# The streamed units at a row pitch of 9216 B in HBM, in a preactivation, quantization and 1x1 convolution kernel on 8 cores

## The diff under test

`others` is declared with rows of 2304 float32 (9216 B), of which the first 2048 (8192 B) hold data; the host fills them so and leaves the other 1024 B of each row zero. The kernel loads `[:, 0:UNIT]` of each unit. The number, order and size of the DMAs, the rows in them and the SBUF side stay as they are. A unit's 128 rows thus span 1,178,624 B from the first to the last byte read in place of 1,048,576 B. `own` and `out` stay without gaps.

```diff
+PITCH = UNIT + 256
...
             for item in items:
-                source = own[item[1], item[2]] if item[0] == "own" else others[item[1]]
+                source = own[item[1], item[2]] if item[0] == "own" else others[item[1]][:, 0:UNIT]
                 wait_emptied(item)
                 sp.dma_start(held(item), source).then_inc(load_of(item)[0], 16)
...
-    others = nc.dram_tensor("others", [rest * units_of, P, UNIT], F32, kind="ExternalInput").ap()
+    others = nc.dram_tensor("others", [rest * units_of, P, PITCH], F32, kind="ExternalInput").ap()
...
-        others = np.concatenate([x[:first], x[last:]], axis=0).reshape(-1, P, UNIT)
+
+        others = np.zeros(((batches - mine) * units_of, P, PITCH), x.dtype)
+        others[:, :, :UNIT] = np.concatenate([x[:first], x[last:]], axis=0).reshape(-1, P, UNIT)
```

## The program it belongs to

```python
def _gn(v, G=32, eps=1e-5):
    g = v.reshape(B_, G, C_ // G, H_, W_)
    m = jnp.mean(g, axis=(2, 3, 4), keepdims=True)
    s = jnp.var(g, axis=(2, 3, 4), keepdims=True)
    return ((g - m) / jnp.sqrt(s + eps)).reshape(v.shape)

def _act_quant(x):
    xc = jnp.clip(x, -8.0, 8.0)
    s = jnp.maximum(jnp.max(jnp.abs(xc)), EPS) / QMAX      # EPS = 1e-8, QMAX = 127
    x_int = jnp.clip(jnp.round(xc / s), -QMAX, QMAX)
    return xc + (x_int * s - xc)

def _weight_quant(w):
    s = jnp.maximum(jnp.mean(jnp.abs(w), axis=(1, 2, 3), keepdims=True), EPS)
    return w + (jnp.clip(jnp.round(w / s), -1.0, 1.0) * s - w)

x = x + conv_1x1(_act_quant(_gn(x)), _weight_quant(weight))
```

## The kernel as it stood

| what | value |
|---|---|
| time, median of 3 runs | 955.48 us (953.23 to 958.63) |
| the profiled execution's own time | 956.92 us |
| its span on the slowest core (core 7) | 955.4 us |
| spans of the 8 cores | 947.5 to 955.4 us |
| busy: PE, DVE, ACT, POOL | 638.3, 756.3, 719.1, 641.5 us |
| queue q1 of the DMA engines | 43776 packets, 314.59 MB, 98.3% of 16 engines' span |
| HBM | 281.05 MB read, 33.55 MB written |

### One profiled run, no edit

One profiled execution on the slowest core, in us unless ns is written; L12 is line 12 of the kernel. 1 busy time (PEld: TensorE's weight loads), 2 busy tenths in 40 slices (PEclk: granted clock), 3 DMA queues, 4 the chain that ended last, 5 costly groups with the idle time before them and its releaser, 6 DMA issues.

```text
span 955.4 us, 9594 instructions; the slowest of 8 cores (947.5 to 955.4 us)
## 1 busy us (share of the span) xinstructions
PE 638.3 (67%) x2185; PEld 365.5 (38%) x2185; DVE 756.3 (79%) x469; ACT 719.1 (75%) x1040; POOL 641.5 (67%) x527
## 2 busy tenths in 40 slices
PE   3767667767767676767676777667676677366660
PEld 2444444444444444444444444444444444100000
DVE  2878877787887787887777778989888889899990
ACT  2978777887878778778878877778787788588860
POOL 4877778787777877777878787778778778100000
PEclk9999999999999999999999999999999999655555
DMA  8999999999999999999999999999999998999998
GB/s 267 335 332 335 336 329 338 341 339 333 339 338 337 336 336 336 334 334 338 341 335 334 337 336 337 333 335 334 341 337 331 324 315 280 300 280 337 346 352 319
DMA packets 43989, 315.22 MB, mean 330 GB/s; under 512 B 5024, under 2 KB 5024, under 8 KB 6048
## 3 DMA queue, kind: packets, MB, share of 16 engines
q1 hardware_dynamic: 43776, 314.59, 98.3%
q10 hardware_dynamic: 160, 0.03, 0.0%
HBM read 281.05 MB, written 33.55 MB: 329 GB/s over the span
## 4 chain that ended last, share of the span: by engine, by line
DMA 34%; SPq 32%; DVE 14%; issue 7%; ACT 3%; PE 3%; POOL 3%; DVEq 0%; ACTq 0%; POOLq 0%
SPq L294 31%; DMA slots<-others 29%; DVE slots L562 7%; DMA slots<-own 6%; DVE levels L509 4%; POOL slots L350 3%; PE product L594 3%; ACT slots L400 2%; DVE levels L553 1%; ACT levels L418 1%; DVE stats L525 1%; ACT product L397 0%; PE product L620 0%; DVE stats L471 0%; DVE levels L493 0%
## 5 line engine op out<-in xcount | busy, mean ns | idle before, releaser
L350 POOL TENSOR_TENSOR slots<-slots 128x512 f32<-128x512 f32 x512 | 639.7, 1271 | 173.1 <-DMA slots<-others 131.8
L594 PE MATMUL product<-slots,levels 128*128 128x256 f32 x2048 | 571.0, 404 | 229.5 <-POOL slots L350 194.6
L509 DVE TENSOR_REDUCE levels<-slots 128x1 f32<-128x2048 f32 x224 | 508.6, 2283 | 159.6 <-ACT slots L400 158.5
L594 PEld LDWEIGHTS product<-slots,levels 128*128 128x128 f32 x2048 | 355.0, 192 | 445.1 <-issue 415.4
L400 ACT ACTIVATE slots<-slots,levels 128x2048 f32<-128x2048 f32 x224 | 448.5, 2002 | 21.3 <-ACT product L397 0.7
L397 ACT ACTIVATE product<-product 128x256 f32<-128x256 f32 x224 | 82.4, 368 | 150.1 <-PE product L594 148.2
L525 DVE TENSOR_REDUCE stats<-slots 128x1 f32<-128x2048 f32 x64 | 145.5, 2276 | 0.0
L418 ACT ACTIVATE levels<-slots,stats 128x1024 int16<-128x1024 f32 (+1 forms) x66 | 79.4, 1213 | 18.5 <-PE product L620 17.3
L620 PE MATMUL product<-levels,w_lhsT 128*128 128x512 bf16 x128 | 65.0, 608 | 37.4 <-DVE levels L553 37.3
L562 DVE SCALAR_TENSOR_TENSOR slots<-product,stats,slots 128x1024 f32<-128x1024 f32 (+1 forms) x66 | 82.1, 1244 | 1.3 <-PE product L620 0.9
L372 ACT ACTIVATE product<-slots,stats 128x2048 f32<-128x2048 f32 x32 | 62.5, 1954 | 0.5 <-ACT product L381 0.2
(11 more groups left out here) (61 smaller groups left out, 21.3 us busy)
## 6 DMA issues: line engine op xcount, KB each, us to landing
slots<-others SPq DMA_DIRECT2D x224, 1024.0 KB, 34.0
slots<-own SPq DMA_DIRECT2D x44, 1024.0 KB, 33.1
out<-slots SPq DMA_DIRECT2D x28, 1024.0 KB, 25.2
out<-slots SPq DMA_DIRECT2D x8, 512.0 KB, 5.3
slots<-weight ACTq DMA_DIRECT2D x2, 16.0 KB, 8.6
```

The costliest lines, as they stand in the source:

```text
L350: pool.tensor_tensor(folded[i % 2][:, to:to + ADDED], held(item)[:, a:a + ADDED], held(item)[:, b:b + ADDED], ALU.add).then_inc(pair_folde ...
L509: nc.vector.tensor_reduce(peaks[:, OWN_BATCHES + n:OWN_BATCHES + n + 1], held(item), AX_X, ALU.max).then_inc(reduced, 1)
L594: mm = pe.matmul(to, sums, folded[i % 2][:, at:at + FOLD], start=opens and at == 0, stop=closes and at + FOLD == PAIRS * ADDED)
```

## A guess before measuring

The prediction took the stream to bound the kernel, with DMA engines always busy at 336 GB/s. Its sum was 955.5 + 0 us, taken as 957 us with a small lean to slower, range 939 to 980 us.

## Timing with the edit

Change in run time: -0.26%.

| what | before | changed |
|---|---|---|
| median of 20 runs each | 956.99 us (953.23 to 960.08) | 954.28 us (952.23 to 956.82) |
| ratio, 95% interval | | 0.9974 (0.9963 to 0.9986) |
| the profiled execution's own time and span | 956.92, 955.4 us | 954.39, 952.9 us |
| spans of the 8 cores | 947.5 to 955.4 us | 945.4 to 952.9 us |

The changed kernel is faster by 0.26%, 2.7 us, a difference that is clear of noise and inside the 0.5% that counts as no change. The instructions, packets and bytes are the same ones in both traces.

A forecast was written before the change was run, and what follows sets the result against it.

The forecast's parts named there:

- the compute engines have room: From 20 to 400 us VectorE, ScalarE and GpSimd are each busy for about 0.8; a rate up to a fifth higher fits.
- SyncE's 122.6 us of waiting: In the stream SyncE waits for emptied slots; the queue covers it, as a load takes 34.0 us from issue to landing.
- the only term: In the stream, the rate at which memory serves rows with gaps of 1024 B between them; put at 0 us.
- the lean to slower: In the stream, a padded unit touches 1.12 times the address range for the same bytes: 957 us taken over 955.5.
- the case of a slower kernel: Wider range costs the stream rate: 326 GB/s instead of 336, 21 us more, kernel 977 us; chance of slower 0.30.
- The other rival: In the stream, 16 engines conflict at power-of-two distances now; padded, 343 GB/s, 685 us, kernel 941 us; chance of faster 0.24.

## Looking back

### Why the prediction was right on the mechanism and wrong on its lean

**The main cause of the outcome, that nearly nothing changed.** The kernel's stream is bound by the bytes that the DMA path brings from memory, and the pitch of the rows does not alter that rate. The loads up to the end of the stream by themselves, with no engine computing, took 908.95 us at a pitch of 8192 B and 908.70 us at 9216 B, in both at 335 to 337 GB/s on the slowest core, and the whole kernel, before and changed, streams at 334 to 338 GB/s on its eight cores. The stream by itself, read three times over on a second chip, took 2178.68 and 2179.04 us. So a pass of it differs by 0.2 us between the pitches, with a standard error of 0.5 (a third of the difference of the means, 0.66 us, and of its standard error, 1.37 us, over three passes).

**What held.** The prediction said that the DMA engines are busy all the time at 336 GB/s, that the compute engines have room, and that SyncE's 122.6 us of waiting for VectorE to empty slots is covered by the queue. Taking all of the computing away left the stream's rate where it was. The prediction said that no byte, row or DMA is added and that the only term is the memory's rate, put at 0 us. The rate stayed at 336 GB/s. 957 us was forecast as the likeliest, with 0.46 on "within 0.5%", and 954.3 us came. The nearness flatters it: the forecast was 1.5 us above the 955.5 us that three runs of the kernel before had given, and over 20 runs that kernel took 957.0 us, so the change moved the time by 2.7 us the other way.

**What failed: the lean to slower.** To the sum of 0 us the prediction added 1.5 us because a padded unit touches 1.12 times the address range. The change came out 2.7 us faster, and in a repeat 1.5 us faster (ratios 0.9974 and 0.9983, both intervals below 1). No row stood behind that term. The runs price it: with twice the range, at a pitch of 16384 B, the kernel took 1.0010 times the time of before (1.0001 to 1.0019), and with one and a half times, at 12288 B on the second chip, 0.9998 (0.9988 to 1.0008). If the range is what costs 0.1% at twice its size, an eighth more is an estimated 0.1 us, and not 1.5. The 326 GB/s that the prediction gave as the case of a slower kernel, 21 us, appeared at no pitch.

**The other rival, engines that get in each other's way at distances of a power of two,** was put at 343 GB/s and 941 us. It isn't there either: pitches of 9216 and 12288 B would both have to gain by per cents over 8192 B. They stand at 0.9974 and 0.9998, and 16384 B, again a power of two, at 1.0010. The Trainium skill, "DMA: Bandwidth & Descriptors", section "Latency and other measured facts", reports copies that went at 164 GB/s with a row pitch of 2 MiB and at 103 GB/s with 4 MiB, and at 214 GB/s again once the pitch of 4 MiB was padded by 4 KiB. No run here has such a pitch, and at 8 to 16 KiB the runs show no fall of that kind.

**Why the rate is a ceiling.** Of the packets of 8192 B, the middle one takes 309 ns in every trace, while the mean is 387.3 ns before the change; 5.9% take over 700 ns. The time over 309 ns is not the compute engines' doing, since the mean is as long with them idle (386.7 ns); that it is waiting for memory is argued and not shown. The Trainium skill, "HBM Reference", section "Specifications (TRN2)", says that two cores share a memory domain and that each gets about 358 GB/s when both stream. The 336 GB/s here are 6% below that; no run here had one core of a pair idle, so the sharing itself is not shown.

**What the small gain is, stays open.** A ratio below 1 was measured twice, 0.9974 and 0.9983. A gain of 2.7 or 1.5 us is not in the stream's rate in memory: the runs of the loads and of the stream alone leave room for about 1 us at most. It is not the size of the tensor (28 unused units at its end: 1.0000, 0.9989 to 1.0011), and not the distance from unit to unit (rows packed and the gap at the end of each unit: 1.0006, 0.9993 to 1.0018). What is left is the gap of 1024 B between rows with the rest of the kernel beside it, be that the computing or the last 115 us of stores and own loads, or a scatter that several runs of one program share. That it lies in how loads fall against the other traffic is only argued. Against a gain of the pitch's own speaks that 16384 B moved the time by 0.1% the other way, also clear of 1, and that in the repeat only the slowest core's span fell clearly (955.6 against 956.8 us), and the mean span of the 8 cores hardly (952.6 against 952.9 us). The mean packet doesn't settle it: 385.6 ns in one trace of the changed kernel and 387.9 ns in another, a slow execution, against 387.3 ns before.

### What to carry to other kernels

Where the DMA engines are busy all the time, run the loads by themselves first. If they keep the rate of the whole kernel, faster engines won't speed up that stretch. Here gaps of 1 to 8 KiB between rows of 8192 B moved the time by at most 0.3%, for better or for worse. Don't lean a forecast on an effect for which no row has a price, and don't read a gain of a quarter of a per cent from one pair of traces: repeat it beside controls that share its size and spacing.

### What the runs showed of the hardware

The layout changes how packet times are spread, and their mean by no more than the traces of one layout differ. For the 8192 B packets from the 3000th to the 34000th DMA record of a trace, mean over the cores:

```
8192 B pitch, before           mean 387.3 ns, under 320 ns 66.2%, over 700 ns 5.9%
9216 B pitch, changed          mean 385.6 ns, under 320 ns 68.8%, over 700 ns 6.3%
9216 B pitch, repeat           mean 387.9 ns, under 320 ns 69.4%, over 700 ns 6.7%
gap at the end of each unit    mean 387.6 ns, under 320 ns 69.3%, over 700 ns 6.7%
28 unused units at the end     mean 388.3 ns, under 320 ns 67.4%, over 700 ns 6.4%
16384 B pitch                  mean 389.3 ns, under 320 ns 67.0%, over 700 ns 6.4%
loads alone, 8192 B            mean 386.7 ns, under 320 ns 67.5%, over 700 ns 6.1%
loads alone, 9216 B            mean 386.4 ns, under 320 ns 69.8%, over 700 ns 6.5%
stream three times, 8192 B     mean 382.0 ns, under 320 ns 68.2%, over 700 ns 5.4%
stream three times, 9216 B     mean 382.0 ns, under 320 ns 70.4%, over 700 ns 5.9%
12288 B pitch, second chip     mean 382.8 ns, under 320 ns 69.8%, over 700 ns 6.0%
```

The stream read three times over was run on the second chip too. Where units lie 1,179,648 B apart, 68.8 to 69.8% of the packets are quick on the first chip, even with the rows packed, against 66.2 to 67.5% where they lie 1 MiB apart; on the second it is 70.4 against 68.2%. In the pairs of kernels with only loads more packets are slow, too (6.5 against 6.1%, 5.9 against 5.4%), and the means agree to 0.3 ns. For the whole kernels the shares of slow packets overlap between the layouts, and two traces of one layout differ by 1.0 ns (8192 B) and 2.3 ns (9216 B) in the mean. And chips differ by more than any pitch: the kernel before took 957.8 and 958.4 us on one chip and 945.1 us on another, 1.3% less.
